# One-hots of a slot in three steps with two buffers, in place of seven steps with four buffers

## What was changed

The 13 groups of a slot are divided into chunks of 4, 4 and 5 groups (20, 20 and 24 pairs), in place of seven chunks of two groups (10 pairs, the last 4). There are two one-hot buffers of 24 pairs in place of four of 10. VectorE works one chunk ahead in place of three. The groups and bursts on TensorE keep their order and size. The index of the next table is split after the second chunk of slot 1 (before: after the fifth), and gathered rows are added after the last chunk of a slot (before: after the sixth).

```diff
-    CHUNK = 2 * GROUP
-    CHUNKS = [(q, min(CHUNK, PAIRS - q)) for q in range(0, PAIRS, CHUNK)]
-    NC, NG = len(CHUNKS), len(GROUPS)
+    NG = len(GROUPS)
+    CUTS = [0, 4, 8, NG]
+    CHUNKS = [(GROUPS[a][0], (GROUPS[b][0] if b < NG else PAIRS) - GROUPS[a][0]) for a, b in zip(CUTS, CUTS[1:])]
+    CHUNK = max(m for _, m in CHUNKS)
+    CHUNK_OF = [c for c in range(len(CUTS) - 1) for _ in range(CUTS[c], CUTS[c + 1])]
+    NB = -(-NG // 2)
+    NC = len(CHUNKS)
-    NBUF = 4
-    AHEAD = 3
+    NBUF = 2
+    AHEAD = NBUF - 1
-    INDEX_AT = (1, 4)
-    SUM_AT = 5
+    INDEX_AT = (1, 1)
+    SUM_AT = 2
...
                 if t * CT + n >= NBUF:
-                    dve.wait_ge(group_ready, t * GT + groups_before(*divmod(n - NBUF + 1, NC)))
+                    x = n - NBUF + 1
+                    dve.wait_ge(group_ready, t * GT + x // NC * NG + CUTS[x % NC])
...
-                c = g // 2
+                c = CHUNK_OF[g]
                 ch = k * NC + c
...
-                if c == NC - 1:
+                if c == NB - 1:
                     last.then_inc(slot_done, 1)
...
-                    for c in range(NC):
+                    for c in range(NB):
                         for g in range(2 * c, min(2 * c + 2, NG)):
```

More of the change, by code:

```diff
@@ L37, in embedding_bag_mlp_program @@
     GROUP = 512 // ROWS
-    CHUNK = 2 * GROUP
     GROUPS = [(q, min(GROUP, PAIRS - q)) for q in range(0, PAIRS, GROUP)]
-    CHUNKS = [(q, min(CHUNK, PAIRS - q)) for q in range(0, PAIRS, CHUNK)]
-    NC, NG = len(CHUNKS), len(GROUPS)
+    NG = len(GROUPS)
[5 more added lines that the diff above has]
+    NC = len(CHUNKS)
     GT, CT = NSLOT * NG, NSLOT * NC
-    NBUF = 4
-    AHEAD = 3
+    NBUF = 2
+    AHEAD = NBUF - 1
     NCNT = 3
-    BURST = [2 * (min(2 * c, NG) * (ROWS // 2) // NG) for c in range(NC + 1)]
+    BURST = [2 * (min(2 * c, NG) * (ROWS // 2) // NG) for c in range(NB + 1)]
     PIECE = [0, 14, 28, 41, LAST, 70, 86, ROWS]
@@ L62, in embedding_bag_mlp_program @@
     MAGIC = 1.5 * 2.0 ** 23
-    assert BAG % GJ == 0 and BAG <= HALF and ROWS % 2 == 0
+    assert BAG % GJ == 0 and BAG <= HALF and ROWS % 2 == 0 and NSLOT * NC % NBUF == 0
     ctx = ExitStack()
@@ L155, in embedding_bag_mlp_program @@
         out_stored = sem("out_stored")
-        def groups_before(s, c):
-            return s * NG + min(2 * c, NG)
         block = ctx.enter_context(nc.Block())
```

## The program it belongs to

```
dense_x  = mlp(dense_features)                       # 512 -> 512 -> 64, relu
pooled   = tables[t][indices[t]].sum(over the bag)   # 26 x (512, 64)
features = concat([dense_x, pooled of all tables])
logits   = mlp(features)                             # 1728 -> 512 -> 1, relu
```

## Baseline

| what | value |
|---|---|
| time, median of 3 runs | 1450.35 us (1445.81 to 1454.07) |
| the profiled execution | 1454.14 us, its span 1452.4 us |
| TensorE busy | 1385.4 us, 95% of the span |
| VectorE busy | 939.1 us, 65% |
| ScalarE busy | 1038.5 us, 72% |
| GpSimd busy | 1082.1 us, 75% |
| granted TensorE clock, mean | 0.982 |

### Profiler output for the unedited kernel

How to read it: one execution, slowest core, us unless ns; L and a number is a source line. 1 busy time by engine, 2 the same in 40 slices (tenths; PEclk the granted TensorE clock), 3 DMA queues, 4 the chain that set the end, 5 groups by cost and what they waited for, 6 DMA issues and landing times.

```text
span 1452.4 us, 59816 instructions
## 1 busy us (share of the span) xinstructions
PE 1385.4 (95%) x27388; PEld 1189.9 (82%) x27388; DVE 939.1 (65%) x1371; ACT 1038.5 (72%) x1124; POOL 1082.1 (75%) x1007
## 2 busy tenths in 40 slices
PE   6999999999999989999999899998989999989898
PEld 2888888888888878888888788887878888878753
DVE  5676767775766757677576677675747768657410
ACT  4787878877687867878777678776776878857600
POOL 5657777777777777777777777777777777777760
PEclk9999999999999999999999999999999999999999
DMA  6413324242232414233332424232332424233130
GB/s 198 116 44 92 84 67 105 58 109 72 72 98 55 104 41 125 53 91 82 70 88 56 111 42 118 71 81 63 80 97 54 104 44 123 62 78 109 38 98 0
DMA packets 65230, 118.15 MB, mean 81 GB/s; under 512 B 22100, under 2 KB 24788, under 8 KB 64982
## 3 DMA queue, kind: packets, MB, share of 16 engines
q1 hardware_dynamic: 32982, 81.50, 18.7%
q0 software_dynamic: 32000, 32.83, 12.2%
HBM read 111.63 MB, written 2.62 MB: 79 GB/s over the span
## 4 chain that ended last, share of the span: by engine, by line
POOL 69%; issue 20%; PE 10%; DMA 1%; DVE 1%; ACT 1%; SPq 0%; DVEq 0%
POOL gathered_rows L234 69%; PE ps_pooled L408 4%; PE ps_counts L425 3%; PE ps_pooled L425 2%; PE ps_counts L392 1%; DMA counts<-d_w1T 1%; ACT counts L339 0%; DVE gathered_sum L276 0%; DMA gathered_rows<-tables,gather_row 0%; DVE onehots L265 0%; ACT counts L343 0%; DVE pooled_stage L328 0%; DVE counts L328 0%; ACT dense_x L343 0%; ACT half_sum L343 0%
## 5 line engine op out<-in xcount | busy, mean ns | idle before, releaser
L234 POOL DMA_INDIRECT gathered_rows<-tables,gather_row x1000 | 1081.3, 1081 | 329.8 <-issue 304.2
L339 ACT ACTIVATE counts<-ps_counts 128x980 f32<-128x980 f32 (+1 forms) x1092 | 1018.2, 982 | 324.7 <-PE ps_counts L392 308.3
L408 PE MATMUL ps_pooled<-counts,table 128*64 128x128 f32 x16464 | 1041.1, 278 | 0.1
L408 PEld LDWEIGHTS ps_pooled<-counts,table 128*64 128x64 f32 x16464 | 899.8, 138 | 48.3 <-issue 0.3
L265 DVE TENSOR_TENSOR onehots<-hi_twice,ramp 128x1280 bf16<-128x1280 bf16 (+1 forms) x588 | 449.8, 765 | 322.9 <-PE ps_counts L392 320.8
L392 PE MATMUL ps_counts<-onehots 50*128 50x98 bf16 x10752 | 348.7, 206 | 51.2 <-DVE onehots L265 48.3
L392 PEld LDWEIGHTS ps_counts<-onehots 50*128 50x128 bf16 x10752 | 260.2, 95 | 157.6 <-issue 84.7
L265 DVE TENSOR_TENSOR onehots<-lo_twice,ramp 128x980 bf16<-128x980 bf16 (+1 forms) x588 | 363.9, 619 | 0.0
L276 DVE TENSOR_REDUCE gathered_sum<-gathered_rows 128x256 f32<-128x1280 f32 x50 | 120.3, 2406 | 130.9 <-DMA gathered_rows<-tables,gather_row 130.8
L343 ACT ACTIVATE counts<-ps_counts,bias_o 128x512 f32<-128x512 f32 x4 | 2.7, 687 | 51.4 <-PE ps_counts L425 51.4
L425 PE MATMUL ps_counts<-counts,table 128*128 128x512 f32 x88 | 39.5, 597 | 0.0
(11 more groups left out here) (27 smaller groups left out, 37.8 us busy)
## 6 DMA issues: line engine op xcount, KB each, us to landing
table<-tables SPq DMA_DIRECT2D x84, 448.0 KB
table<-tables SPq DMA_DIRECT2D x42, 416.0 KB
gathered_rows<-tables,gather_row POOLq DMA_INDIRECT x1000
table<-tables SPq DMA_DIRECT2D x21, 336.0 KB
table<-o_w1T SPq DMA_DIRECT2D x1, 3072.0 KB, 14.4
index<-bag_index SPq DMA_DIRECT2D x21, 128.0 KB
pooled_spill<-pooled_stage SPq DMA_DIRECT2D x10, 256.0 KB
counts<-pooled_spill SPq DMA_DIRECT2D x1, 2560.0 KB
```

What stands on the lines that cost most here:

```text
L234: nc.gpsimd.indirect_dma_start(g_buf[n % 2][:, s, j, :], None, tables.rearrange("t v e -> (t v) e"), bass.IndirectOffsetOnAxis(g_row[:, c: ...
L339: nc.scalar.activation(out, src, ACT.Copy).then_inc(counts_ready, 1)
L408: last = nc.tensor.matmul(ps_acc[t % 2][h:h + HALF, k * SLOT:(k + 1) * SLOT], tab[t % 2][:, l * E:(l + 1) * E], cnt[:, l, :], start=(l < 2 ...
```

## Forecast, written ahead of the run

GpSimd's gathers were taken to pace the kernel. Longer hi steps would hold gathers 2.9 us per slot, 1.2 more than now, over 81 slots 100 us, taken as 90: 1540 us, range 1495 to 1565.

## On the chip

The edit cost 5.2% of the run time.

| what | before | after |
|---|---|---|
| time, median of 4 runs each | 1452.21 us (1445.81 to 1454.78) | 1525.88 us (1525.43 to 1527.91) |
| span of the profiled execution | 1452.4 us | 1524.3 us |
| GpSimd busy | 1082.1 us | 1158.5 us |
| VectorE busy | 939.1 us | 876.1 us |
| TensorE busy | 1385.4 us | 1394.6 us |

The change makes the kernel slower: the ratio of after to before is 1.0517 (95% interval 1.0479 to 1.0555), or 74 us. The time of before was measured again beside it, hence 1452.21.

What follows compares the result with a forecast made beforehand.

Steps and rivals of the forecast that it cites:

- The gathers as the pacing work: GpSimd, whole kernel: 1000 gathers almost without pause, 1081 us busy and 304 us issue gaps, set the pace.
- A gather is held to the end of the step: GpSimd beside VectorE: a gather meeting a running one-hot step waits for its end, on average 0.14 us per gather before.
- one way to a faster kernel: Gathers held only for some bounded time: six steps catch fewer than fourteen, about 1425 us; chance of over 0.5% faster 0.07.
- Eight steps fewer a slot bring nothing: VectorE: removing eight of fourteen steps per slot saves some 0.07 us each, but not on the path.
- Fewer buffers cost little: One-hot buffers between VectorE and TensorE: lead in pairs no smaller at the sums, TensorE's slack grows, so little is added.
- How long a hi step holds a gather: VectorE's long hi steps: each catches one gather for 0.87 us on average (1.13 large chunk), 2.9 us per slot.

## Review

### Why the prediction was right, and where one term was too large

**The main cause.** GpSimd's 1000 gathers pace this kernel, and a gather that meets a running bf16 one-hot instruction of VectorE is held until that instruction ends. The change made these instructions about twice as long, so the mean gather grew from 1081 to 1158 ns: 76 us over 1000 gathers, and the kernel became 74 us slower (1452.2 to 1525.9 us). With the long chunks and the two buffers kept, but each one-hot instruction cut to at most 10 pairs, the kernel took 1454.4 us, the time of before; cut to 5 pairs it took 1388.1 us. With 960 of the 1000 gathers left out, the changed kernel and the one before took 1387.9 and 1387.8 us.

**The gathers as the pacing work: right.** The forecast read this from GpSimd's 69% of the chain that ended last and from its lack of waits other than issue gaps. In the kernel after it is 70%, and the last gather starts at 1484.5 us in place of 1411.8: 72.7 us later, where the whole span is 71.9 us longer. The rest of the kernel behind it did not change.

**A gather is held to the end of the step: right.** The forecast named one way to a faster kernel (about 1425 us): a hold for some bounded time only. It is refuted by a gather of 2.53 us that ended 0.82 us behind a 1.76 us step, and by the others: of 308 gathers that began at least 0.05 us into a one-hot instruction of the kernel after, 307 ended 0.82 us behind it. An undisturbed gather takes 0.94 us.

**Eight steps fewer a slot bring nothing: right.** A slot is 128 samples of one table, 84 in all. VectorE lost 63 us of work (939.1 to 876.1 us), 0.09 us for each of the 672 steps where the forecast had 0.07, and waited 139 us more for gathered rows (130.8 to 270.1).

**Fewer buffers cost little: right.** Without the gathers the two versions are equal to 0.2 us. The growth of TensorE's waits for one-hots from 48.3 to 110.9 us looks like a cost of the smaller lead, but with 10-pair instructions in the same two buffers it was 48.7 us.

**How long a hi step holds a gather: too large.** A hi step is the first of the two one-hot instructions of a chunk, a lo step the second. The forecast took each long hi step to catch one gather at an even spread of phases, 0.87 us for 20 pairs and 1.13 us for 24: 2.9 us a slot, 100 us more than before in all, cut to 90, and so 1540 us. The counts below are from all gathers and VectorE instructions in the timelines; a gather is put to the instruction that ran 0.12 us after its start (0.94 less 0.82 us), and its hold is its time less 0.94 us.

```
kernel   running on VectorE      gathers   mean hold   sum
after    hi step, 20 pairs       168       0.57 us      95.4 us
after    hi step, 24 pairs        93       1.17 us     108.4 us
after    lo step, 24 pairs        83       0.05 us       4.1 us
after    nothing                 506       0.00 us       0.8 us
before   hi step, 10 pairs       297       0.28 us      82.1 us
before   lo step, 10 pairs       204       0.21 us      43.1 us
```

That nearly every long hi step catches a gather was right (167 of 168, and 83 of 84). But the phases are not spread evenly, since a held gather is set free at the end of a step and the next ones follow every 1.24 us from there. The 168 steps of 20 pairs held one for 0.57 us, not 0.87, which is 50 us less; the 84 steps of 24 pairs held 1.29 us each (108.4 / 84), not 1.13, which is 13 us more. The holds of all gathers come to 2.6 us a slot ((1158 - 940) ns x 1000 / 84), where the sum had 2.9, and before they were 1.7. The difference of 0.9 us, over 81 slots, is 74 us, the measured one. Since a hold is the time that the instruction has still to run, the sizes are set by where in it a gather begins: 68 of the 93 gathers at 24-pair steps began within the first 0.15 us, and 108 of the 168 at 20-pair steps 0.6 to 0.9 us in. Why they begin there is not shown; no run shifted them.

### What to carry to other kernels

Where GpSimd issues many DMAs and paces the end, cut the VectorE instructions that hold them short (here the bf16 one-hots), even though VectorE then has more work: in this kernel 1003 us of VectorE work in instructions of 5 pairs ran 138 us faster than 876 us in instructions of 20 and 24. See first whether an engine's wait is its own: TensorE's wait for one-hots more than doubled here, and it was back at 48.7 us with the same two one-hot buffers once the instructions were short. And compare the shortest duration of an instruction (0.94 us) with its mean (1.08 us): the gap shows contention that no wait in the profile names.

### What the runs showed of the hardware that was not expected

**A gather that begins together with an instruction slips through.** With 5-pair instructions the mean gather was 990 ns, a hold of 0.05 us, a third of the 0.14 us at 10 pairs, although more gathers met a one-hot instruction: 653, against 535 in the kernel before (counted 0.12 us after the gather's start). Of these, 420 had begun at least 0.05 us after the start of the instruction, and every one ended 0.82 us behind it, to within 0.03 us: a mean hold of 0.11 us. The other 233 began from 0.12 us before to 0.05 us after its start, and 228 of them were not held. The timeline of the kernel with 5-pair instructions shows two of them, with VectorE at work without a pause from 153.95 to 157.02:

```profile
153.95 1.74 DVE L269 TENSOR_TENSOR onehots<-hi_twice,ramp 128x640 bf16<-128x640 bf16 x4 [1.04 <-PE ps_counts L396]
...
154.36 0.94 POOL L235 DMA_INDIRECT gathered_rows<-tables,gather_row  x1 [0.30 <-issue]
...
155.61 0.94 POOL L235 DMA_INDIRECT gathered_rows<-tables,gather_row  x1 [0.30 <-issue]
...
155.61 1.41 DVE L269 TENSOR_TENSOR onehots<-lo_twice,ramp 128x490 bf16<-128x490 bf16 x4
```

The second of the four hi instructions also started at 154.36, and the first lo instruction started with the gather of 155.61. VectorE pays a little instead: the hi instructions beside such a gather took 0.518 us on average in place of 0.486, the lo instructions 0.446 in place of 0.405. So a hold by a short instruction is no cheaper than its length gives; the many gathers that escape bring the mean further down. In the kernel before 22 of 36 gathers in this position escaped, in the changed kernel 11 of 39. Why so many begin at a boundary with 5-pair instructions, no run tells.

**A late one-hot costs TensorE more than the wait.** The stretches of the kernel after, TensorE alone (us, PE busy, granted clock, DMA share, GB/s):

```profile
600.00:700.00 100.00, 92.15 (x1892) 0.95 0.27 63
677.80:682.90 5.10, 4.96 (x68) 0.50 0.12 23
```

And its timeline behind the wait, 20 count products each:

```profile
677.94 1.00 PE L394 MATMUL ps_counts<-onehots 50*128 50x98 bf16 x20 [7.85 <-DVE onehots L267]
...
682.06 1.00 PE L394 MATMUL ps_counts<-onehots 50*128 50x98 bf16 x20
...
685.25 0.62 PE L394 MATMUL ps_counts<-onehots 50*128 50x98 bf16 x20
```

Behind the idle 7.85 us, the granted clock was 0.50, the 1.2 GHz level, for 5 us, and 20 products took 1.00 us in place of 0.62. The Trainium skill, "TensorE: Matmul & The Clock Gate", section "What's actually happening", has the clock fall to this level after idle time and come back under load; the trace agrees. Between the changed kernel and the one with 5-pair instructions, TensorE's idle time before the count products differs by 111 us (114.1 less 2.9) and its busy time by 26 us (1394.6 less 1368.2), for the same instructions; together that is the 138 us of the two spans. This is also why the kernels without gathers came out at 1388 us: the forecast for them took only the wait of 48 us off the time before, and not the 17 us of busy time (1385.4 less 1368.0) that went with it.
